# GpSimd's low-half subtraction in four pieces, and expert-row gathers issued two by two

**Trace summary.** One profiled execution on the slowest core, in us unless ns is written; L12 is line 12 of the kernel. 1 busy time (PEld: TensorE's weight loads), 2 busy tenths in 40 slices (PEclk: granted clock), 3 DMA queues, 4 the chain that ended last, 5 costly groups with the idle time before them and its releaser, 6 DMA issues. The chain is left out here.

```text
span 769.0 us, 13902 instructions
## 1 busy us (share of the span) xinstructions
PE 684.4 (89%) x3862; PEld 556.1 (72%) x3863; DVE 596.1 (78%) x1441; ACT 430.4 (56%) x962; POOL 328.5 (43%) x495
## 2 busy tenths in 40 slices
PE   3899999699999988999999999999865698888875
PEld 2788888466666656888888888888743587777765
DVE  6379898755555538778888989888752699999997
ACT  2276666422222216555666566566536688888872
POOL 6011165300001106556566545522131277777775
PEclk9999999899999999999999999999976799999999
DMA  7234264011111112222111111210000000000001
GB/s 247 86 137 168 97 226 176 16 39 50 42 42 54 35 46 79 70 82 68 41 55 51 45 56 41 51 35 27 0 1 0 0 1 1 2 1 1 1 1 55
DMA packets 34973, 42.84 MB, mean 56 GB/s; under 512 B 4720, under 2 KB 31152, under 8 KB 33904
## 3 DMA queue, kind: packets, MB, share of 16 engines
q1 hardware_dynamic: 32336, 35.21, 14.3%
q0 software_dynamic: 2592, 7.08, 2.7%
HBM read 33.10 MB, written 9.18 MB: 55 GB/s over the span
## 5 line engine op out<-in xcount | busy, mean ns | idle before, releaser
L1245 ACT ACTIVATE sc<-sc,nmax 128x128 f32<-128x128 f32 (+3 forms) x128 | 71.5, 559 | 48.0 <-DVE nmax L1294 48.0
L807 PE MATMUL ps<-ew,xT 128*128 x184 | 84.3, 601 | 0.7 <-ACT xT L840 0.4
L1871 DVE TENSOR_TENSOR_SCAN hs<-da,ps 128x512 f32<-128x512 f32 x64 | 74.2, 1197 | 0.0
L64 POOL TENSOR_SCALAR wq_h<-wq_raw 128x256 fp32r<-128x256 f32 x48 | 19.9, 415 | 116.7 <-PE ps L59 64.8
L1303 DVE TENSOR_SCALAR sc<-sc,rrec 128x128 f32<-128x128 f32 (+3 forms) x128 | 63.2, 494 | 4.6
L1294 DVE CUSTOM_DVE_ANT_0 sc<-ps,index 128x128 f32<-128x128 f32 (+3 forms) x128 | 61.6, 484 | 4.5 <-PE ps L59 0.8
L771 POOL DMA_DIRECT2D y_scratch<-e_y x22 | 12.0, 546 | 123.2 <-DVE e_y L870 123.2
L1308 DVE TENSOR_TENSOR pT_l<-ps,pT_h 128x128 fp32r<-128x128 f32 (+3 forms) x128 | 61.7, 484 | 3.2 <-ACT pT_h L1238 0.9
L1238 ACT ACTIVATE pT_h<-ps 128x128 fp32r<-128x128 f32 (+3 forms) x128 | 55.0, 430 | 16.3 <-PE ps L1177 13.7
L589 DVE SCALAR_TENSOR_TENSOR index<-irelu,small,index 128x128 f32<-128x128 f32 (+3 forms) x128 | 63.4, 554 | 0.8 <-ACT irelu L565 0.2
L1502 POOL TENSOR_SCALAR xbt<-index,crow 128x256 f32<-128x256 f32 x96 | 48.0, 517 | 33.2 <-DVE index L1862 33.2
(11 more groups left out here) (240 smaller groups left out, 2162.7 us busy)
## 6 DMA issues: line engine op xcount, KB each, us to landing
ew<-in_L_experts SPq DMA_DIRECT2D x8, 1536.0 KB, 6.7
wq_raw<-in_L_attn_wq SPq DMA_DIRECT2D x32, 128.0 KB, 2.2
wo_raw<-in_L_attn_wo SPq DMA_DIRECT2D x32, 128.0 KB, 2.2
slots_scratch<-zero_row SPq DMA_DIRECT2D x1, 2944.0 KB, 11.0
xg<-slots_scratch SPq DMA_DIRECT2D x23, 128.0 KB, 2.0
y_scratch<-e_y POOLq DMA_DIRECT2D x22, 128.0 KB, 2.0
wq_raw<-in_L_attn_wq_idx SPq DMA_DIRECT2D x16, 128.0 KB, 2.2
xg<-in_L_mlp SPq DMA_DIRECT2D x8, 256.0 KB, 2.7
```

What stands on the lines that cost most here:

```text
L807: last = pe.matmul(ps[:, bank, :], xT[:, u, k, :], ewf[:, bass.ds(e * WE + (at + k * HE), HE)], start=k == 0, stop=k == KD - 1)
L1245: act.activation(pr[:, u, j, 0:width(j)], sc[:, u, j, 0:width(j)], ACT.Exp, bias=nmax[:, u, j:j + 1], scale=-1.0, accum_out=rowsum[:, u, j ...
L1871: dve.tensor_tensor_scan(hs[:, p % RH, k, :], da[:, p % RD, k, :], ps[:, DB + k, :], 0.0, ALU.mult, ALU.add).then_inc(s_scan, 1)
```

**Old kernel.**

| | value |
|---|---|
| time, median of three runs | 770.55 us |
| profiled execution: time / span | 770.63 us / 769.0 us |
| busy: TensorE, VectorE, ScalarE, GpSimd | 89%, 78%, 56%, 43% |
| attention with gathers, 330 to 350 us: TensorE, VectorE busy | 18.70, 16.30 us of 20 |
| attention without gathers, 390 to 410 us | 19.85, 17.89 us of 20 |
| last stage, 670 to 690 us: TensorE, VectorE, GpSimd busy | 17.65, 19.97, 15.00 us of 20 |
| granted TensorE clock in these three stretches | 1.00 |

**Reference program.**

```python
# layer 0: attention over 32 selected keys (16 heads), plus two of eight experts a token
combine = jnp.zeros((T, E), x.dtype).at[jnp.arange(T)[:, None], sel].set(rw)
for e in range(E):
    g = jax.nn.silu(x @ w_gate[e]) * (x @ w_up[e])
    y = g @ w_down[e]
    out = out + combine[:, e:e + 1] * y
...
# layer 1: a state-space scan (16 states, 256 channels), plus the feed-forward branch
h = jax.nn.silu(jnp.einsum('bsh,hi->bsi', x, w_gate)) * jnp.einsum('bsh,hi->bsi', x, w_up)
h_sparse = _sparsify_2to4(h)          # of every 4 values the 2 largest by magnitude are kept
return jnp.einsum('bsi,ih->bsh', h_sparse, w_down)      # I = 1024, H = 256
```

**Patch.** The gathers of a call of `split` are issued two behind each of its two output-weight splits, no longer four at its end. The subtraction of 1024 columns becomes four of 256, each of which counts on the semaphore; the waits on it are scaled by four.

```diff
+                    def fetch(j):
+                        for m in range(PICKS):
+                            pool.indirect_dma_start(
+                                y_pick[m][:, j, :], None, y_dram,
+                                bass.IndirectOffsetOnAxis(slot[:, j, m:m + 1], 0)).then_inc(y_in, 16)
+
                     def split(i, more=True):
                         if not isinstance(i, int) or i > 0:
                             split_q(pool, i, 1)
                         split_o(i, 0)
+                        fetching = isinstance(i, int) and i < FETCH
+                        if fetching:
+                            fetch(2 * i)
                         if more:
                             split_q(pool, i + 1, 0)
                         split_o(i, 1)
+                        if fetching:
+                            fetch(2 * i + 1)
...
                     for i in range(FETCH):
                         split(i)
-                        for j in range(i * NT // FETCH, (i + 1) * NT // FETCH):
-                            for m in range(PICKS):
-                                pool.indirect_dma_start(
-                                    y_pick[m][:, j, :], None, y_dram,
-                                    bass.IndirectOffsetOnAxis(slot[:, j, m:m + 1], 0)).then_inc(y_in, 16)
...
-                        pool.tensor_tensor(hT_l, hT, hT_h.bitcast(F32),
-                                           ALU.subtract).then_inc(ht_lo, 1)
+                        for at in range(0, FC, 2):
+                            pool.tensor_tensor(hT_l[:, at:at + 2, :], hT[:, at:at + 2, :],
+                                               hT_h[:, at:at + 2, :].bitcast(F32),
+                                               ALU.subtract).then_inc(ht_lo, 1)
...
-                        pe.wait_ge(ht_lo, i + 1)
+                        pe.wait_ge(ht_lo, 4 * (i + 1))
...
-                            act.wait_ge(ht_lo, i)
+                            act.wait_ge(ht_lo, 4 * i)
```

More of the change, by code:

```diff
@@ L1113, in _ @@
                     FETCH = 4
+                    assert NT == 2 * FETCH
                     for u in range(2):
```

**Outcome.** Run time stayed within half a per cent, up by 0.27%.

The changed kernel took 771.6 us, the median of 20 runs, against 769.5 us for the kernel before, also over 20 runs: a ratio of 1.0027, 95% interval 1.0016 to 1.0039, so 1.2 to 3.0 us slower. The prediction was 766.5 us, range 760 to 769.5. The profiled execution took 771.52 us, its span is 769.9 us.

What follows compares the result with a forecast made beforehand. The prediction took TensorE to set the pace in attention and VectorE in the last stage. It counted 3.7 us off for the gathers and nothing lost by the pieces, with up to 7 us possible: 766.5 us, range 760 to 769.5.

Steps and rivals of the forecast that it cites:

- All three waits of TensorE for GpSimd's low half of a query weight, 3.7 us in all, vanish: Attention loop: gathers placed two by two remove TensorE's three waits for GpSimd, -3.7 us.
- two gathers cost: Attention loop: two gathers take about 2.5 us and fit GpSimd's 2.50 us idle before the next query weight.
- the late split moves: Attention loop: the query-weight split comes some 2.5 us earlier, against TensorE waits of at most 1.3 us.
- That is worth 3.7 us: Attention loop: the vanished waits were counted as -3.7 us.
- The pieces end 0.4 to 0.7 us later: Last stage: four subtractions of 256 columns take 2.9 us plus a starting wait, against 3.49 us for one.
- TensorE loses nothing by it: Last stage: TensorE reads the subtraction's result over 1 us later, so the later end loses nothing.
- GpSimd's 512-column addition behind them most likely still meets the same gap in VectorE's work: Last stage: starting 0.5 us later, the addition keeps the loss of about 1.0 us in seven of eight tiles.
- The hope that a later start might miss the count: Last stage: a little later, the addition would miss the gap, worth up to 7 us unless it hits another VectorE instruction.
- The way to the other side, one more collision a tile of 1 us: Last stage: pieces or addition collide with VectorE once more per tile, 1 us times seven against 3.7 us: 774 us.

**Why the prediction was wrong.**

The main cause: GpSimd and VectorE hold each other up, and the change moved GpSimd's work onto VectorE's in both places. The cut subtraction makes GpSimd some 0.4 us later in every tile of the last stage, which VectorE bounds: a tile there takes 20.10 us where it took 19.80 us, and the subtraction in four pieces alone makes the kernel 1.2 to 3.9 us slower, where the prediction put nothing. One uncut subtraction that is merely delayed by 128 columns of extra work shows the same tile (20.12 us) and a loss of 0.5 to 3.6 us. Against that the gathers two by two alone gain only 0.1 to 2.5 us, where the prediction put 3.7.

- *All three waits of TensorE for GpSimd's low half of a query weight, 3.7 us in all, vanish: right.* None is left in the changed kernel, and two heads in that stretch take 16.37 us where they took 17.52 us. The steps to it came out smaller than forecast: two gathers cost 3.1 us and not 2.5 (0.80 us ahead of the first, then 1.04, 0.30 and 0.95), and the late split moves 2.0 us forward, not 2.5 (7.1 us behind the second output-weight split of its call, where it was 9.1), which is still enough against waits of at most 1.3 us.
- *That is worth 3.7 us: wrong as a net value.* The step that failed is the count of what the move touches. It asked only whether two gathers fit the idle time ahead of the next query weight, and not where the work behind them would go. In the first of the four calls that gather, TensorE had not waited for GpSimd at all, so there was nothing to gain, but the gathers moved there too. GpSimd's cast and subtraction of the feed-forward piece now start 10.3 us after its first output-weight split (287.35 to 297.61), where it was 6.2 us (288.66 to 294.89), and fall on VectorE's two scalings: 1.79 and 1.71 us, where they took 0.49 and 0.35 us. TensorE waits 1.88 us instead of 0.68 us and then runs at the lower clock level (0.63 us a matmul of 512 columns, not 0.40) for some 3 us. From the first output-weight split to GpSimd's product with the skip weights of the second sequence, ahead of the scan, the changed kernel needs 275.52 us, against 276.75 us before: 1.2 us gained of 3.7. With the gathers alone, where the clock did not fall, it is 274.31 us: 2.4 gained. With the first four gathers put back behind the cast, the other twelve two by two and the subtraction uncut, it is 272.5 us, so the whole 3.7 us were there to be had, and that kernel is 3.0 to 6.1 us faster than before (766.2 us).
- *The pieces end 0.4 to 0.7 us later: right* (3.91 us against 3.49). *TensorE loses nothing by it: right;* the pieces end at 660.84 and its matmuls on them start at 661.77.
- *GpSimd's 512-column addition behind them most likely still meets the same gap in VectorE's work, and the loss of about 1.0 us a tile stays as it is: wrong, and this is the step that turned the sign.* VectorE counts magnitudes there, and the count ends with four sums behind a semaphore wait. Before, the addition started at 662.80, just as the count began (662.78), got in some 0.7 us later (an estimate: its 1.95 us less the 1.28 us that it takes undelayed), about where the count waits, and cost VectorE 1.0 us. In the changed kernel the scaled inputs ahead of it run into the count themselves and take 2.06 us, not 1.40; the addition then starts inside the four sums. These take 2.28 us to the scan, against 2.00 us before, 1.19 us with that addition left out and 0.93 us in the first tile (609.06 to 609.99 in the trace of the kernel before), where GpSimd has nothing to do. The hope that a later start might miss the count was not met.
- *The way to the other side, one more collision a tile of 1 us: the right mechanism, the wrong size;* it was 0.3 us a tile, from the first tile's subtraction to the eighth's 1.9 us, and 0.4 us more behind that, where VectorE's waits for GpSimd's half of the result grew from 1.6 to 2.1 us.
- *The sum:* 770.55 us less the 3.7 us is 766.85; the forecast of 766.5 took 0.35 us more off without a term for it.

That the loss follows the shift and not one instruction shows when the addition is left out: four pieces still make a tile 0.27 us longer than one (19.00 and 18.73 us), as GpSimd's scalings then fall on the steps with which VectorE zeroes the dropped values (1.69 us, not 1.41).

The Trainium skill, "SBUF — State Buffer", section "Who interferes with whom", says that GpSimd shares a port pair with VectorE, that a VectorE instruction with two SBUF inputs contends with a GpSimd instruction that reads SBUF, and that the later one is blocked until the other is done. The traces agree where it matters: the stalled sums read both inputs from SBUF and lose up to 1.1 us under the 1.31 us addition, while the scan, with one input in PSUM, takes 2.32 or 2.33 us for two whether GpSimd is busy or not. They show one thing more: the addition that started at 662.80 was, by the 0.7 us above, kept out over three VectorE instructions in a row, not one. The same section names the tensor-scalar operation among those that can take the pair, and the stalled scaling is of that kind; the trace shows its 1.79 us, not the mode it ran in.

What stays open: the changed kernel lost 1.2 to 3.0 us in repeated runs, and these two places account for a net 1.1 us in its trace: 1.2 gained in attention, and 2.3 lost from the start of the first tile's subtraction to the end, which took 151.93 us and 149.61 us before. Another 1.1 us lies between the skip product and that subtraction (55.1 us, and 54.0 before), and 1.3 us the other way ahead of the first output-weight split, before anything that the change touches. In the stretch from the skip product to the first tile's subtraction VectorE waits 0.85 us for matmuls that are still at the lower clock level (granted clock 0.50 in 606 to 610 us), in the changed kernel and not in the one profile of before. It is not shown to belong to the change: of the five profiles with the gathers of before (54.0 to 55.4 us for this stretch) the same wait stands in those with the pieces alone, with one piece delayed, and with the addition left out and one piece; it is absent in the kernel before and with the addition left out and four pieces. The three profiles with gathers two by two (54.9 to 56.0 us) all have it.

**What to carry to other kernels.**

Where VectorE bounds a stage, GpSimd's instructions are placed by what VectorE does under them. Here those that read SBUF cost nothing under VectorE's scan, which has one input in PSUM (2.32 or 2.33 us for two, with GpSimd busy or idle), and up to 1.1 us under its sums, which have both in SBUF. A GpSimd instruction made 0.4 us longer can cost through its successors though nobody waits for it: 0.3 us a tile here. Before moving or cutting one, list which VectorE instruction each later GpSimd instruction will land on, in every place where the code runs, the first call included. A long VectorE instruction whose equals are short marks such a place, as 1.27 us beside 0.28 us did in the kernel before.

**What the runs showed that was not expected.**

- The kernel before already lost about 7 us to one addition of GpSimd in four: with it left out the time fell from 770.96 to 763.75 us (5.9 to 8.9 us), for eight instructions of 1.3 us each.
- A row of VectorE instructions keeps GpSimd out, and GpSimd gets in at a break: the uncut subtraction took 3.49 us when it began under VectorE's comparisons and 2.35 us when it did not (in the last tile), and the delayed one took 2.35 us behind a 128-column subtraction that had taken 1.59 us, with the wait in it.
- After 1.88 us of idle TensorE its clock was at the lower level for some 3 us, in the one trace of the changed kernel; after 1.39 us at the same place, with the gathers alone, the granted clock stayed at 1.00. The two kernels are the same up to the last stage; their attention differs by 1.2 us (275.52 and 274.31 us from the first output-weight split to the skip product), the longer wait included.
